# Attention's loop over pairs of heads written out, and head 1's search moved into head 0's slots

### What is the reference?

```python
xn = layernorm(x)                                   # x: (1, 4096, 512)
fused = einsum('btc,fc->btf', xn, W_attn)           # W_attn: (1536, 512)
Q_std, K_std, V, Q_low, K_low = split(fused)        # 16 heads: 24, 24, 32, 8, 8 features
Qf = concat([ws * Q_std, where(use_ra, wr * K_low, ws * Q_low)])
Kf = concat([ws * K_std, where(use_ra, wr * Q_low, ws * K_low)])
probs = softmax(where(causal, Qf @ Kf.T / sqrt(32), -inf))
attn = (probs @ V) @ W_proj.T
gate = silu((xn @ fp8(gate_w)) * gate_scale)        # gate_w, up_w: (512, 1536)
up = (xn @ fp8(up_w)) * up_scale
ffn = ((gate * up) @ fp8(down_w)) * down_scale
return x + attn + ffn
```

### Which lines change?

On all five engines the loop over pairs of heads becomes a Python loop, so the seven passes are written out one after the other with constant wait values and addresses. In front of it PE's and DVE's eight batches of search for head 1 are gone; in the first pass head 0's slots 4 to 64 hold all 68 batches, two in each even slot and two in slots 21, 37 and 53. A small multiplication of the first stage (`w_factor[:, 2:3]`) moves from DVE to POOL, with a semaphore of its own.

```diff
@@ first stage, POOL
+            pool.wait_ge(proj_factor, 1)
+            nc.gpsimd.tensor_tensor(w_factor[:, 2:3], w_factor[:, 1:2], keep["v_scale"][:, :], ALU.mult)
@@ first stage, DVE
-                    nc.vector.reciprocal(w_factor[:, 0:1], w_factor[:, 1:2])
-                    nc.vector.tensor_tensor(w_factor[:, 2:3], w_factor[:, 1:2], keep["v_scale"][:, :], ALU.mult)
+                    nc.vector.reciprocal(w_factor[:, 0:1], w_factor[:, 1:2]).then_inc(proj_factor, 1)
...
+OPENING_EXTRA = [21, 37, 53]
...
-def batches_at(slot):
-
-    return [c for c in range(NBATCH) if BATCH_SLOT[c] == slot]
+def opening_slots():
+    order = sorted([n for n in range(PV_LAG, END_SLOT) if in_halves(n - PV_LAG)] + OPENING_EXTRA)
+    return [order[c // 2] for c in range(NBATCH)]
+
+
+OPENING_SLOT = opening_slots()
+
+
+def batches_at(slot, opening=False):
+
+    return [c for c in range(NBATCH) if (OPENING_SLOT if opening else BATCH_SLOT)[c] == slot]
@@ attention, POOL
-            with pool.Fori(0, LAST_IT) as it:
+            for it in range(LAST_IT):
@@ attention, PE
-                for c in batches_at(k) if base else ():
+                for c in batches_at(k, it == 0 and ahead == 1) if base else ():
                     pe_search(pe, base, c)
...
             pe.wait_ge(filled, 6)
-            for k in (*range(BEGIN_SLOT, NPAIR), *range(PV_LAG)):
-                for c in batches_at(k):
-                    pe_search(pe, search_base(0, 1), c)
-            with pe.Fori(0, LAST_IT) as it:
+            for it in range(LAST_IT):
                 for n in range(PV_LAG, NIT + PV_LAG):
                     slot(it, n)
@@ attention, DVE
-            for k in range(BEGIN_SLOT, NPAIR):
-                for c in batches_at(k):
-                    dve_search(dve, search_base(0, 1), c)
-
...
-                for c in batches_at(k) if base else ():
+                for c in batches_at(k, it == 0 and ahead == 1) if base else ():
                     dve_search(dve, base, c)
...
-            with dve.Fori(0, LAST_IT) as it:
+            for it in range(LAST_IT):
@@ attention, ACT
-            with act.Fori(0, LAST_IT) as it:
+            for it in range(LAST_IT):
@@ attention, SP
-            with sp.Fori(0, LAST_IT) as it:
+            for it in range(LAST_IT):
```

More of the change, by code:

```diff
@@ L156, in token_phase @@
         proj_peak_all = sem("proj_peak_all")
+        proj_factor = sem("proj_factor")
         searches = [first_batches(t) for t in range(NT)]
```

### What did one profiled run look like?

How to read it: one execution, slowest core, us unless ns; L and a number is a source line. 1 busy time by engine, 2 the same in 40 slices (tenths; PEclk the granted TensorE clock), 3 DMA queues, 4 the chain that set the end, 5 groups by cost and what they waited for, 6 DMA issues and landing times. The chain is left out here.

```text
span 2738.6 us, 56000 instructions
## 1 busy us (share of the span) xinstructions
PE 2562.7 (94%) x19401; PEld 1150.2 (42%) x19424; DVE 1787.9 (65%) x2021; ACT 1499.2 (55%) x2705; POOL 1060.1 (39%) x657
## 2 busy tenths in 40 slices
PE   3899999999996999999999999999999999999798
PEld 1344444444442444344444444444444444434233
DVE  6634434443543877777778678687687777785665
ACT  3522222222221777677677677677677777767343
POOL 1000000000002655555556555465565555656454
PEclk9999999999997999999999999999999999999899
DMA  7310111011014121221221212212212122122554
GB/s 271 108 68 20 49 68 34 31 64 54 11 64 94 62 80 36 63 66 49 63 52 57 69 39 60 68 46 67 53 52 73 37 59 72 43 54 61 170 180 154
DMA packets 168619, 193.07 MB, mean 71 GB/s; under 512 B 93580, under 2 KB 112524, under 8 KB 168364
## 3 DMA queue, kind: packets, MB, share of 16 engines
q1 hardware_dynamic: 164016, 177.84, 22.0%
q10 hardware_dynamic: 4348, 11.69, 1.4%
HBM read 113.67 MB, written 75.43 MB: 69 GB/s over the span
## 5 line engine op out<-in xcount | busy, mean ns | idle before, releaser
L1371 ACT ACTIVATE probs<-scores_out 128x512 f32<-128x512 f32 (+3 forms) x2304 | 1229.8, 560 | 569.8 <-PE scores_out L1120 341.0
L1069 POOL TENSOR_TENSOR probs_low<-probs 128x1024 f16<-128x1024 f32 (+1 forms) x576 | 957.1, 1663 | 794.7 <-ACT probs L1371 794.5
L963 DVE TENSOR_REDUCE row_max<-search 128x2 f32<-128x1024 f32 x840 | 988.8, 1220 | 254.4 <-PE search L931 254.1
L1120 PE MATMUL scores_out<-q_sb,k_sb 97*64 97x512 f16 (+3 forms) x4608 | 813.2, 372 | 85.2 <-ACT probs L1371 42.5
L1149 PE MATMUL scores_out<-probs,v_sb 128*64 128x512 f32 (+1 forms) x2304 | 613.0, 587 | 0.0
L1120 PEld LDWEIGHTS scores_out<-q_sb,k_sb 97*64 97x64 f16 x4608 | 271.6, 108 | 705.8 <-ACT probs L1371 560.6
L337 PE MATMUL gate_up_ps<-xt_part,gate_up 128*128 128x512 f16 x1536 | 342.1, 381 | 4.6 <-ACT gate L435 3.9
L1161 PE MATMUL scores_out<-probs,v_parts 128*64 128x512 bf16 (+2 forms) x2304 | 344.9, 360 | 0.0
L1161 PE MATMUL scores_out<-probs_low,v_parts 128*64 128x512 f16 (+2 forms) x1152 | 230.5, 350 | 0.0
L337 PEld LDWEIGHTS gate_up_ps<-xt_part,gate_up 128*128 128x128 bf16 x1536 | 148.1, 98 | 186.4 <-issue 9.9
L604 DVE SCALAR_TENSOR_TENSOR fuse<-gate_up_ps,up_scale,gate 128x512 f32<-128x512 f32 x96 | 72.1, 751 | 193.8 <-PE gate_up_ps L337 183.4
(11 more groups left out here) (147 smaller groups left out, 1974.1 us busy)
## 6 DMA issues: line engine op xcount, KB each, us to landing
out_scratch<-out_sb SPq DMA_DIRECT2D x120, 256.0 KB
qk_scratch<-qk_part SPq DMA_DIRECT2D x128, 128.0 KB, 2.1
v_scratch<-v_rows SPq DMA_DIRECT2D x32, 512.0 KB, 2.6
v_sb<-v_scratch SPq DMA_DIRECT2D x16, 1024.0 KB, 10.6
attn_part<-qk_scratch SPq DMA_DIRECT2D x30, 512.0 KB
k_sb<-qk_scratch SPq DMA_DIRECT2D x96, 128.0 KB, 2.6
q_sb<-qk_scratch SPq DMA_DIRECT2D x48, 224.0 KB, 3.7
x_sb<-in_x SPq DMA_DIRECT2D x8, 1024.0 KB, 14.6
```

The source lines that it names most:

```text
L963: ins = nc.vector.reduce_max(row_max[:, lo:lo + 2, j], banks, AX.X)
L1069: nc.gpsimd.tensor_tensor(probs_low[:, buf, 0:width], probs[:, n % NP_BUF, 0:width], probs_high[:, n % NP_BUF, 0:width, 1], ALU.subtract)\
L1120: mm = nc.tensor.matmul(bank[h:h + 2 * D, 0:width], k_sb[s][0:ROWS + 1, j * P + h:j * P + h + 2 * D], q_sb[s][0:ROWS + 1, i * QT + q0:(i + ...
L1371: nc.scalar.activation(probs[:, n % NP_BUF, col:col + width], scores[m % BANKS][:, 0:width], ACT.Exp, scale=EXP_SCALE).then_inc(exp_done, 1)
```

### What were the times without the change?

| | before |
|---|---|
| time, median of 3 runs | 2740.15 us (2738.1 to 2742.63) |
| profiled execution, its own time | 2740.55 us |
| its span | 2738.6 us |
| PE busy | 2562.7 us (94%) |
| PEld busy | 1150.2 us (42%) |
| DVE busy | 1787.9 us (65%) |
| ACT busy | 1499.2 us (55%) |
| POOL busy | 1060.1 us (39%) |
| mean granted PE clock | 0.982 of full speed |

### Faster or slower?

The edit saved 0.88% of the run time.

| | before | after |
|---|---|---|
| time, median of 4 runs each | 2739.49 us (2738.1 to 2742.63) | 2716.43 us (2711.55 to 2719.98) |
| ratio after to before, 95% interval | | 0.9912 (0.9899 to 0.9925) |
| profiled execution, its own time | 2740.55 us | 2716.32 us |
| its span | 2738.6 us | 2714.5 us |
| instructions | 56000 | 47802 |

The account below looks back on a forecast made before the run. The prediction took PE to bound attention, its windows nearly full except at the loop's turns. From 2740 us it took 32 us for the turns and 3 us for the opening, giving 2705 us, range 2693 to 2717 us.

Parts of the forecast that it names:

- The turns: Six turns of the pair loop in attention: 5.4 us each from PE's issue wait and lower clock, 32 us gained.
- No new wait for instructions: Written-out seams between passes: each becomes an ordinary slot, with no new wait of PE for instructions expected.
- The rival: Longer program arrives too slowly, PE stops once per head: 14 stops of 5.4 us, 2781 us; chance of slower 0.04.
- The opening: Attention's opening, with head 1's first eight search batches moved into head 0's slots: 3 us of gain left.
- The start: First product of attention: held until POOL's split of v at 875.9 us, PE starting about 6 us earlier.
- The price of the batches: Eight batches in head 0's slots: four times 0.40 us on PE, and small waits for DVE in slots 21, 37, 53.
- The small multiplication on POOL: First-stage multiplication moved to POOL: sits in an idle stretch and counts nothing.

### Why was the prediction right in its time, and wrong about the opening?

The main cause of the measured outcome is the turn of PE's own hardware loop. With every loop written out and the search left in front, as before, the kernel took 2708.66 us (0.988 of before). With PE alone put back into its loop it took 2740.97 us (0.9998 of before), and PE again waited six times for "issue", 20.9 us in all. With PE alone written out and the four other engines looped it took 2713.78 us. The moved search took back a part: the whole change is at 2716.43 us, against a forecast of 2705 us with a range of 2693 to 2717 us. The time lies inside by 0.6 us, while the change's own runs spread over 8.4 us, so that it lies inside is partly luck.

**The turns: right, and nearly in size.** The prediction took 5.4 us for each of six turns, 3.5 us of waiting and the rest for running at the lower clock after it, 32 us in all. The lead, that is, how much earlier DVE copies a given output tile than in the kernel before, grew by 33.8 us over the six turns, 5.6 us each. Seams between heads at which the loop used to turn went from 8.64 to 3.34 us, and the seam without a turn was 3.33 us before: nothing of a turn is left. How the 5.6 us divide between the wait and the lower clock wasn't measured apart. A window at one turn, 1318 to 1322 us, had a granted clock of 0.50, the lower of the two levels (1.2 of 2.4 GHz), after PE had stood idle; the same window is at 1.00 after the change. The Trainium skill's page "Runtime: NRT & Kernel Launch", in its section "Instruction fetch mechanics", says "Branching breaks sequential prefetch" and that a taken branch to a page of code no longer held makes the engine wait for a fetch. The trace agrees that PE stood at each of six branches back, 3.5 us on average, and it shows transfers of instructions there: inside each of the six stops of the kernel before, one packet of 16 KB starts on the queue q8, 0.6 to 0.8 us after PE stopped, and PE goes on 1.5 to 1.7 us after the packet is done. With PE's loop back alone q8 moved 177 packets, as before, against 153 with it written out: 24 more for six turns. That PE waited for just this packet is inferred from the order in time. The queues in the first stop, 1096.88 to 1100.65 us of the kernel before, in which nothing but these three packets started (packets, MB, share of the transfer engines' time):

```profile
q8 instruction: 1, 0.02, 2.3%
q14 instruction: 2, 0.02, 1.5%
```

**No new wait for instructions: right.** The rival was that the longer program arrives too slowly and PE stops once a head, at 2781 us. PE's waits from 890 to 2500 us have no "issue" after. Fewer instruction bytes were moved, not more (below).

**One engine or all: not asked by the prediction.** It put the turn's cost on PE because PE's wait was the one labelled "issue". That held for 28.4 us, measured with PE alone written out. The rest, 0.9 us a turn, came with the loops of the other four engines, which PE's stop had covered; at the first seam PE then waited 0.98 us for ACT. Which of the four it is wasn't tested.

**The opening: the wrong step.** The prediction had the first product held until POOL's split of v at 875.9 us, so that PE would start 6 us earlier, and left 3 us of that after head 1's first eight batches of search moved from the front into head 0's slots. Both halves were off.

- The start. POOL's 10.19 us of issue before the split was taken as fixed. It goes with POOL's own loop, though why isn't shown: it was 8.73 us with only PE's loop written out, and in the five kernels with POOL's loop written out POOL waited 2.06 to 2.93 us, also with PE looped and with the search in front. The split came at 862.59 us. PE, too, had stood 8.92 us before the first of the eight batches (873.85 us), ahead of the product; in the change the first search comes after the product, at 870.73 us, and waits 1.39 us for the transfer of its inputs. The copy of head 0's first output tile came 16.22 us earlier, and less the 3.08 us by which the first stage ended earlier, 13.14 us instead of 6.
- What it ran into. The earlier start met inputs and buffers that weren't ready. SP still had the projection's weights to issue, 13.62 us; the store of tile 0 stood behind them; DVE waited 8.51 us to reuse that tile's buffer; the next maxima stood behind that copy, and PE's search waited 7.38 us for them; and from the copy of tile 2 to that of tile 3 the mean granted clock was 0.74, where it was 1.00 before. One wait of PE for late keys took 2.0 us more. From tile 1 to tile 3 the lead fell from 16.22 to 2.22 us, 14.0 us. The prediction had no term for this. With the weights' load moved away, DVE's wait was still 4.58 us and the lead fell by 11.5 us; with the two stores also given to ACT, DVE's wait was gone but ACT waited instead, and the lead fell by 5.7 us from tile 1 to 3 after falling by 5.3 us from tile 0 to 1.
- The price of the batches. The prediction took 3 us for them: four times 0.40 us on PE, and some waits for DVE. From tile 3 to tile 7 of head 0 the three kernels with the search moved lost 5.25, 5.27 and 5.27 us (the change, the change with the weights' load moved, and that with the two stores given to ACT as well), whatever happened before. In the change 3.0 us of it were more busy time of PE and 2.2 us waits of the search for DVE. The kernel with the search in front lost nothing there.

The opening's term thus was 13.14 - 14.00 - 5.25 = -6.1 us, not +3: 9.1 of the 11.4 us between forecast and measurement. The last two heads, where the lead fell by 5.6 us, add to it; what the turns gave beyond the forecast (1.8 us) and the earlier end of the first stage (3.1 us) take from it. That makes 9.8 us; behind the last copy another 1.2 us of the lead go, as the spans differ by 24.1 us. The prediction had no term for the first stage, which ended 3.1 to 4.1 us earlier in all five kernels with PE's loop written out and not where PE alone was looped, and none for the last heads. There the five other kernels lost 0.2 to 3.0 us with nothing changed, and the runs of each changed kernel spread over 3 to 8 us. What makes that part vary stays open.

**The small multiplication on POOL: right.** The kernel that has it, with only PE looped, ended the first stage at 852.93 us, against 852.90 us before.

### What carries over to other kernels?

In this kernel a hardware loop's turn was paid by the engine that bounds the stage, and in two ways: the wait itself, 3.5 of 5.6 us, and a lower clock after it. Count the "issue" waits of that engine against the number of turns, then write out that engine's loop first; 28.4 of 33.8 us came from one engine. When the front of a stage is emptied so that work starts earlier, look up which transfers and buffer releases the work will meet at its new time: a start that came 13 us earlier was given back within three tiles, and the batches cost 5.25 us in their new slots on top. The written-out loops with the search left in front were the faster kernel, 2708.66 us against 2716.43 us.

### What did the runs show of the hardware that was not expected?

- A loop doesn't save instruction traffic here, it adds to it. The queues that carry instructions moved 2.90 + 0.64 MB for 56000 instructions before, and 2.51 + 0.52 MB for 47802 after, some 63 bytes per executed instruction in both; that isn't a constant, for with only PE looped it is 67 and with only PE written out 60. With only PE looped one of the queues is back at 2.90 MB, 24 packets of 16 KB more than with PE written out. The profile's queues, first before, then with only PE looped, then after:

```profile
q8 instruction: 177, 2.90, 0.5%
q14 instruction: 78, 0.64, 0.1%
```

```profile
q8 instruction: 177, 2.90, 0.5%
q14 instruction: 64, 0.52, 0.1%
```

```profile
q8 instruction: 153, 2.51, 0.4%
q14 instruction: 64, 0.52, 0.1%
```

- An engine can stand in front of its loop too. POOL stood 10.19 and 8.73 us for "issue" before its split of v in the two kernels that keep POOL's loop, and 2.06 to 2.93 us, for ACT, in the five with POOL written out. Why isn't shown.
- Turns of several engines overlap. All five together cost 5.6 us a turn, PE alone kept looped also all of it (2740.97 us), and the four others without PE 0.9 us a turn.
